# Nineteen side blocks instead of thirteen, and the x1 chain of row blocks 4 to 15 one visit later

### What is the reference?

```python
h = jnp.maximum(_layernorm(x, axis=-1), 0.0)      # x: 8192 x 128, float32
x1 = silu((adj @ h) @ W + b)                      # adj: 8192 x 8192, entries 0 or 1, float32
x2 = silu((adj @ x1) @ W + b)                     # W: 128 x 128
return x + x2
```

### What was edited?

Side blocks become nineteen, of rows 2 to 14: column 0 of rows 2 to 10 in phase 1 (nine visits instead of thirteen), columns 0 and 1 of rows 11 and 12 in phase 2, columns 0 to 2 of rows 13 and 14 in phase 3. A side block is no longer a `both` visit of its own row. All are taken by VectorE with the sum. The ten of phases 2 and 3 are counted by ScalarE at their visit; only those of phase 1 are loaded again late. Their sums gather over two or three visits in banks that are then free (`side_banks`). In phases 4 and later every place of the `x1` chain moves one visit on. The number of visits stays the same.

```diff
...
 SIDE_ROWS = tuple(range(2, RB - 1))
+SIDES_IN = {1: SIDE_ROWS[:9], 2: SIDE_ROWS[9:11], 3: SIDE_ROWS[11:]}
+SIDE_COLUMNS = {n: range(phase) for phase, rows in SIDES_IN.items() for n in rows}
+SIDE_PLACES = {2: ((0.12, 11, 0), (0.55, 11, 1), (0.65, 12, 0), (0.85, 12, 1)),
+               3: ((0.12, 13, 0), (0.3, 13, 1), (0.55, 13, 2), (0.65, 14, 0), (0.77, 14, 1), (0.9, 14, 2))}
 SIDES_FROM = 3
...
 LATE_ROWS = (2, 3)
-LATE_KINDS = ("side",)
 LATE_SLOTS = 4
...
         return {"neigh": -1, "z": -1, "bias": 0, "swish": 0, "low": 1}
-    return {"neigh": 1, "z": 2, "bias": 5, "swish": 5, "low": 8}
+    if phase < 4:
+        return {"neigh": 1, "z": 2, "bias": 5, "swish": 5, "low": 8}
+    return {"neigh": 2, "z": 3, "bias": 6, "swish": 6, "low": 9}
...
     runs = [[c for c in (2 * g, 2 * g + 1) if c >= row] for g in range(row // 2, GR)]
-    known = list(range(1 if row in SIDE_ROWS else 0, row))
+    known = list(range(len(SIDE_COLUMNS.get(row, ())), row))
     if row == 1 and SIDE_ROWS:
         order = [(1, c, kind_of(1, c)) for run in runs for c in run]
-        sides = [(n, 0, "side") for n in SIDE_ROWS]
-        mixed = order[:SIDES_FROM]
-        for k in range(max(len(order) - SIDES_FROM, len(sides))):
-            mixed += sides[k:k + 1] + order[SIDES_FROM + k:SIDES_FROM + 1 + k]
+        sides = [(n, 0, "side") for n in SIDES_IN[1]]
+        step = (len(order) - SIDES_FROM) / len(sides)
+        placed = [(k, v) for k, v in enumerate(order)]
+        placed += [(SIDES_FROM - 0.5 + k * step, v) for k, v in enumerate(sides)]
+        mixed = [v for _, v in sorted(placed)]
         return mixed + [(1, 0, "both")]
...
     placed += [((k + 0.6) / len(more), 2, k, [v]) for k, v in enumerate(more)]
+    placed += [(at, 3, n, [(n, c, "side")]) for at, n, c in SIDE_PLACES.get(row, ())]
     return [v for _, _, _, vs in sorted(placed) for v in vs]
...
-    return v.kind in LATE_KINDS or v.kind in ("pack", "lone") and v.row in (0,) + LATE_ROWS
+    return v.kind == "side" and v.phase == 1 or v.kind in ("pack", "lone") and v.row in (0,) + LATE_ROWS
...
 SIDES = [i for i, v in enumerate(VISITS) if v.kind == "side"]
+SIDE_ENDS = [i for i in SIDES if VISITS[i].c == SIDE_COLUMNS[VISITS[i].row][-1]]
...
             return buf.rearrange("p (a n) -> p a n", a=2)
+
+        def side_banks(n):
+
+            phase = len(SIDE_COLUMNS[SIDE_ROWS[n]])
+            if phase == 1:
+                return bank_first[0] if n % 2 else bank_again, bank_unit[n % 2]
+            return bank_again, bank_both[(phase + 1) % 2]
...
-                n, row = SIDES.index(i), VISITS[i].row
+                row = VISITS[i].row
+                n = SIDE_ROWS.index(row)
                 sc.wait_ge(side_first, n + 1)
-                nc.scalar.activation(parked(row), in_halves((bank_first[0] if n % 2 else bank_again)[:, :]),
+                nc.scalar.activation(parked(row), in_halves(side_banks(n)[0][:, :]),
                                      ACT.Copy, scale=UNSCALE).then_inc(side_parked, 1)
                 sc.wait_ge(visit_used, USED[i])
-                nc.scalar.activation(acc[:, row, :], bank_unit[n % 2][:, :], ACT.Copy, scale=UNSCALE)\
+                nc.scalar.activation(acc[:, row, :], side_banks(n)[1][:, :], ACT.Copy, scale=UNSCALE)\
                   .then_inc(side_copied, 1)
...
                     count(i)
-                if i - 2 in SIDES:
+                if i - 2 in SIDE_ENDS:
                     if i - 2 == SIDES[0]:
...
                     pe.wait_ge(neigh_copied, v.row - 1)
-                    if v.row == 2 and SIDES:
-                        pe.wait_ge(side_parked, len(SIDES))
+                    if v.row == 2:
+                        pe.wait_ge(side_parked, len(SIDES_IN[1]))
                 if v.kind in ("both", "side", "again"):
...
                     pe.wait_ge(both_taken, v.row - 2)
+                    pe.wait_ge(side_copied, SIDE_ROWS.index(max(SIDES_IN[min(v.row - 1, 3)])) + 1)
                 pe.wait_ge(vector_took, VECTOR_TOOK[i])
...
-                n, v = SIDES.index(i), VISITS[i]
+                v = VISITS[i]
+                n, columns = SIDE_ROWS.index(v.row), SIDE_COLUMNS[v.row]
+                begins, ends = v.c == columns[0], v.c == columns[-1]
+                apart = 2 if v.phase == 1 else 1
                 if n == 1:
                     pe.wait_ge(neigh_copied, 1)
-                if n >= 2:
-                    pe.wait_ge(side_parked, n - 1)
+                if n >= 2 and begins:
+                    pe.wait_ge(side_parked, n + 1 - apart)
                 pe.wait_ge(vector_took, VECTOR_TOOK[i])
-                for parts, bank in ((h_parts, bank_first[0] if n % 2 else bank_again), (x1_parts, bank_unit[n % 2])):
+                for parts, bank in zip((h_parts, x1_parts), side_banks(n)):
                     if parts is x1_parts:
                         pe.wait_ge(x1_ready, v.c + 1)
-                        if n >= 2:
-                            pe.wait_ge(side_copied, n - 1)
+                        if n >= 2 and begins:
+                            pe.wait_ge(side_copied, n + 1 - apart)
+                        if v.phase > 1 and begins:
+                            pe.wait_ge(both_taken, v.phase - 1)
                     for t in range(TPC):
...
                                                     f8ring[:, F8_SLOT[i], t * NB:(t + 1) * NB],
-                                                    start=t == 0 and part == 0, stop=t == TPC - 1 and part == 1)
-                    last.then_inc(side_first if parts is h_parts else visit_used, 1)
+                                                    start=begins and t == 0 and part == 0,
+                                                    stop=ends and t == TPC - 1 and part == 1)
+                    if parts is x1_parts:
+                        last.then_inc(visit_used, 1)
+                    elif ends:
+                        last.then_inc(side_first, 1)
...
                     pe.wait_ge(unit_added, n - 1)
-                elif SIDES:
-                    pe.wait_ge(side_copied, len(SIDES))
+                else:
+                    pe.wait_ge(side_copied, len(SIDES_IN[1]))
                 half = 0 if is_lone(row, chunks[0] // 2) else chunks[0] % 2
...
```

### What does the profiler show before the change?

How to read it: one execution, slowest core, us unless ns; L and a number is a source line. 1 busy time by engine, 2 the same in 40 slices (tenths; PEclk the granted TensorE clock), 3 DMA queues, 4 the chain that set the end, 5 groups by cost and what they waited for, 6 DMA issues and landing times.

```text
span 965.0 us, 12426 instructions
## 1 busy us (share of the span) xinstructions
PE 922.4 (96%) x4354; PEld 431.5 (45%) x4354; DVE 736.5 (76%) x1254; ACT 621.4 (64%) x903; POOL 0.2 (0%) x4
## 2 busy tenths in 40 slices
PE   2879999998999999999999999999999999999997
PEld 0334443444444444444444444444444444544554
DVE  7988889999999988978879798877878534343455
ACT  6947641159898886949586878585848246795711
POOL 0000000000000000000000000000000000000000
PEclk9899999999999999999999999999999999999999
DMA  9999999999999998979898999898989495998601
GB/s 381 398 421 420 421 420 420 422 421 420 406 406 398 410 378 325 405 304 380 313 376 355 387 363 405 338 365 347 376 296 361 192 372 210 421 405 346 259 23 57
DMA packets 48449, 340.73 MB, mean 353 GB/s; under 512 B 5376, under 2 KB 5888, under 8 KB 7808
## 3 DMA queue, kind: packets, MB, share of 16 engines
q1 hardware_dynamic: 48384, 339.89, 88.4%
HBM read 335.68 MB, written 4.19 MB: 352 GB/s over the span
## 4 chain that ended last, share of the span: by engine, by line
PE 80%; DMA 9%; DVE 8%; issue 2%; ACT 0%; DVEq 0%; SPq 0%
PE bank_first L1007 33%; PE bank_unit L1044 21%; PE bank_both L1014 18%; DMA adj_ring<-adj_dram 7%; DVE f_ring L698 3%; PE bank_again L1014 2%; PE bank_z L982 2%; DMA x_parts<-adj_dram 2%; DVE f_ring L693 1%; PE bank_unit L1034 1%; DVE unpacked L653 1%; DVE folded L715 1%; PE bank_again L1034 1%; PE bank_first L1034 1%; PE bank_first L982 1%
## 5 line engine op out<-in xcount | busy, mean ns | idle before, releaser
L1007 PE MATMUL bank_first<-f_ring,h_parts 128*128 128x512 fp8e4 x1944 | 502.4, 382 | 35.0 <-DVE h_parts L681 21.4
L693 DVE SCALAR_TENSOR_TENSOR f_ring<-adj_ring,columns 128x2048 fp8e4<-128x2048 f32 x140 | 318.3, 2287 | 36.5 <-PE bank_both L1014 26.9
L1007 PEld LDWEIGHTS bank_first<-f_ring,h_parts 128*128 128x128 f16 x1944 | 189.9, 99 | 270.1 <-issue 24.8
L512 ACT ACTIVATE signs<-adj_ring 128x2048 uint8<-128x2048 uint32 x126 | 239.9, 1904 | 74.2 <-DMA adj_ring<-adj_dram 73.2
L1014 PE MATMUL bank_both<-f_ring,x_parts 128*128 128x512 fp8e4 x856 | 254.6, 379 | 0.0
L1044 PE MATMUL bank_unit<-unpacked,x_parts 128*128 128x512 fp8e4 x992 | 219.7, 379 | 0.0
L520 ACT ACTIVATE signs<-adj_ring 128x1024 uint8<-128x1024 uint32 x172 | 192.1, 1120 | 14.8 <-DMA adj_ring<-adj_dram 13.5
L698 DVE TENSOR_SCALAR f_ring<-adj_ring 128x2048 fp8e4<-128x2048 f32 x122 | 148.3, 1221 | 24.2 <-PE bank_both L1014 12.8
L1044 PEld LDWEIGHTS bank_unit<-unpacked,x_parts 128*128 128x128 f16 x992 | 97.0, 98 | 113.7
L748 DVE TENSOR_SCALAR unpacked<-packed 128x128 uint32<-128x128 uint32 (+1 forms) x340 | 61.9, 253 | 88.9 <-PE bank_unit L1044 88.9
L1014 PEld LDWEIGHTS bank_both<-f_ring,x_parts 128*128 128x128 f16 x856 | 83.7, 98 | 101.0
(11 more groups left out here) (76 smaller groups left out, 355.1 us busy)
## 6 DMA issues: line engine op xcount, KB each, us to landing
adj_ring<-adj_dram SPq DMA_DIRECT2D x262, 1024.0 KB, 8.3
h_parts<-adj_dram SPq DMA_DIRECT2D x44, 1024.0 KB, 7.5
x_parts<-adj_dram SPq DMA_DIRECT2D x6, 1024.0 KB, 23.6
acc<-x_dram SPq DMA_DIRECT2D x4, 1024.0 KB, 9.9
adj_ring<-x_dram SPq DMA_DIRECT2D x1, 4096.0 KB, 12.0
out_dram<-adj_ring SPq DMA_DIRECT2D x15, 256.0 KB, 2.0
out_dram<-adj_ring SPq DMA_DIRECT2D x2, 128.0 KB, 1.8
w_sb<-w_dram SPq DMA_DIRECT2D x1, 64.0 KB, 20.7
```

The costliest lines, as they stand in the source:

```text
L512: nc.scalar.activation(signs[:, SCALAR_TOOK[i] % 2, :], words, ACT.Sign, accum_out=filled_direct[:, k:k + 1]).then_inc(scalar_took, 1)
L693: nc.vector.scalar_tensor_tensor(out=to, in0=word, scalar=1.0, in1=code.broadcast_to([P, CHUNK]), op0=ALU.is_equal, op1=ALU.mult, saturate ...
L1007: last = nc.tensor.matmul(bank_first[v.row % 2][:, :], part[:, v.c * TPC + t, :], adj_tile, start=i == FIRST_OF[v.row] and t == 0 and part ...
```

### What were the times without the change?

| | before |
|---|---|
| time, median of 3 (lowest to highest), us | 967.84 (967.46 to 968.15) |
| profiled execution: time, us | 966.79 |
| profiled execution: span, us | 965.0 |
| TensorE busy (matmuls), us | 922.4 (x4354) |
| VectorE busy, us | 736.5 |
| ScalarE busy, us | 621.4 |
| loads of adjacency blocks of 1 MB | 262 + 44 + 6 |
| chain that ended last | PE 80%, DMA 9%, DVE 8%, issue 2% |

### What happened to the run time?

About level: a run takes 0.33% less time than it did.

The changed kernel takes 965.12 us (median of 11 runs, 962.46 to 967.25) against 968.15 us (967.23 to 970.2): ratio 0.9967, interval 0.9958 to 0.9977, so about 3 us faster. The kernel before was timed again beside it, hence 968.15 us here and not the 967.84 of its three earlier runs. Timed a second time it took 964.88 us beside 969.77 us, ratio 0.9958 (0.9944 to 0.9972).

What follows compares the result with a forecast made beforehand. Loads were taken to bound the kernel until phase 4's end, TensorE's remaining work behind it. Net 6.0 us plus 1.36 from the shift made 7.4; less 1.5 for collisions, this gave 962.0 us, range 959.0 to 966.2.

Steps and rivals of the forecast that it cites:

- 7.4 us of gain: Whole kernel: 6.0 us net from filled waits in phases 2 to 4, plus phase 8's idle 1.36 us removed.
- 1.5 us for collisions: Phases 2 and 3: loads, VectorE and TensorE almost equally loaded, four slots not smoothing every collision; 1.5 us off, an estimate.
- The loads set the pace until the end of phase 4: Up to near 249 us: DMA at 420 GB/s, about 2.5 us a block, so TensorE waits in phases 2 to 4.
- Six blocks more by then: By the end of phase 4: 96 blocks given instead of 90, six more loads of 2.5 us, 15.0 us later.
- twelve groups of 8 matmuls done: By the end of phase 4: 12 more groups done at 1.75 us, 21.0 us falling away in phases 11 to 14.
- net 6.0: Phases 2 to 4: 21.0 us of matmuls removed against 15.0 us of loads added, 6.0 us gained.
- The shift of the x1 chain: Phase 8: one more block taken ahead ends VectorE's 2.62 us merge wait and TensorE's 1.36 us idling.
- VectorE as the limit: Phases 1 to 4: ten new side visits each delay loads about 0.9 us, near 971 us; slower outcome's chance 0.07.
- The four late loads saved: Late in the kernel: four loads vanish under a busy TensorE and bring nothing.

### Why was the prediction right in direction, and only about half of the gain came?

The forecast was 962.0 us, from 7.4 us of gain less 1.5 us for collisions; measured were 965.12, inside the range of 959.0 to 966.2 but near its upper end. The main cause of the measured outcome: moving side blocks (blocks visited early and used for both products) into the phases in which the loads set the pace does fill the time in which TensorE waited, but more than half of that gain was lost at a single visit. There VectorE did 1.84 us of other work (a low part of x1, 0.68, and an unpack, 1.16) ahead of the take (the conversion to float8) of the second side block of row 11, whose load had already landed. TensorE stood idle for 3.46 us, and its clock then fell to the lower level. With that other work placed behind the take the kernel took 962.37 us (ratio 0.9939 to the kernel before, 0.9922 to 0.9955), where the change as made has 0.9967 (0.9958 to 0.9977). By the traces, from the first side block to the issue of the last store, it is 5.52 us shorter than the kernel before, and the change as made 2.23.

- **The loads set the pace until the end of phase 4, near 249 us.** Right for the kernel before, where the loads moved 420 to 423 GB/s in every 20 us from 40 to 240 us and TensorE waited for blocks. In the changed kernel only in part: from 160 to 240 us TensorE was busy for 20.00 of every 20 us, and the loads moved 365, 394, 422 and 386 GB/s (401, 406, 418 and 384 with the other work behind the take). There the moved work filled TensorE completely, and the loads fell behind their pace; the sum had no such term. Behind the first visits of phase 5 TensorE had no idle row up to 950 us, as forecast.
- **Six blocks more by then, 15.0 us, and twelve groups of 8 matmuls done, 21.0 us; net 6.0.** That the moved work fills the waits was right, as the kernel with the other work behind the take shows: TensorE's waits from the first side block to the last block of phase 4 add up to 8.84 us before, 6.08 after, and 4.29 with that work moved. (A group of 8 starts 1.73 us behind the one before, so twelve are 20.7 us and the net is 5.7.) The last block of phase 4 should have started 15.0 us behind its old 245.46 us, at 260.5. It started at 265.45, or 264.8 with the 0.65 us taken off by which this execution was late at its first side block. With the other work behind the take it was 262.23, or 261.5. So some 4.3 us of the net gain were missing as the change was made, and 1.0 us with that work moved. The side blocks alone, without the shift of the x1 chain, were worth only about 1 us, ratio 0.9991 (0.9981 to 1.0001).
- **1.5 us taken off for collisions.** This is the step that failed, in size. I spread the collisions over two phases as a small estimate. They came as one hole at one visit, whose price could have been added up beforehand: the row of VectorE's instructions between two takes there is 1.23 (fold) + 0.68 + 1.16 + 2.28 us, which is 5.35 us, while TensorE has 1.73 us of work in the block before. (The load landed about 1.8 us before the take began; so with the other work moved, 1.78 us of the hole remain.) Measured, the hole of 3.46 us and the 1.5 us by which the matmuls behind it were slower come to 4.9 us, where 1.5 had been taken off. What remains of the hole hangs on when that load lands, which no row from before the change shows.
- **Not foreseen: the clock.** The 8 matmuls behind the 3.46 us of idleness took 3.21 us to the start of the next group instead of 1.73, at a granted clock of 0.62; in a second profiled execution it was 0.50. The Trainium skill ("TensorE: Matmul & The Clock Gate", Part 1) gives the two levels and says that an idle array falls back to the lower one; the trace agrees, with 0.62 and 0.50 over these 4 us. With 12 matmuls of no use in that hole the clock stayed at 1.00 and the traces were 2.1 and 3.1 us shorter in two pairs; the medians differed by 0.4 us only (964.88 and 964.45), with overlapping intervals, but they mix executions with a short and a long end, and like against like the difference is 2.0 and 2.7 us, an estimate.
- **The shift of the x1 chain (the steps that turn a finished row block into x1, in phases 4 and later one visit later), 1.4 us.** Half right. It removes VectorE's wait at the merges (30.2 us in the whole kernel before, 8.2 after) and with it TensorE's 1.36 us in phase 8. But in phase 5 both merges now stand right ahead of a take with a sum, and TensorE waits 0.85 us there. The shift alone took 968.21 us, ratio 0.9990 (0.9980 to 0.9999), about 1 us less than the kernel before.
- **VectorE as the limit, 971 us.** It did not come: VectorE was busy 15 to 19.8 of each 20 us between 140 and 260 us, and the hole is its order, not its total. The four late loads saved brought nothing that a trace shows; TensorE had no idle row between 300 and 900 us, as forecast.

### What carries over to other kernels?

Where one engine prepares blocks for another in order, the time between two finished blocks counts, not the busy share: add up what stands between two takes at the visits that get new work, and compare it with what the consumer still has in its slots. Filling waits by moving work forward pays as the difference of two sums (loads added, work removed); check it first by the start of one landmark block, which showed the missing 4.3 us more sharply than the total time. And a hole at TensorE can cost more than its own length (here 1.5 and 2.8 us more, at the lower clock), so it is worth closing before smaller ones.

### What did the runs show of the hardware?

- A wait of 3.46 us at TensorE was followed by a granted clock of 0.50 to 0.62 over the next 4 us in both profiled executions of the changed kernel, and of 0.57 with the side blocks alone. A wait of 1.78 us at the same visit was not followed by a step, nor was 0.87 us behind 12 added matmuls.
- Where TensorE is late, the loads slow down: in the two stretches of 20 us from 160 us they moved 420 GB/s each before, where TensorE still waited for blocks, 365 and 394 in the changed kernel, 401 and 406 with the other work behind the take, 402 and 407 with the matmuls added. TensorE was busy all the time in the last three, and VectorE waited for it (1.79 us before one take of the changed kernel). So the hole with its slow matmuls took about 36 and 12 GB/s, and the rest of the fall came without it.
- The end of the span follows the issue of the last store by a short or a long distance: 2.6 us before (962.42 to 965.0) and with the other work behind the take (957.63 to 960.2), 4.3 and 4.8 us for the changed kernel (960.84 to 965.1, 961.07 to 965.9), 4.5 with the side blocks alone (961.87 to 966.4), 4.4 with the shift alone (961.86 to 966.3). With the matmuls added it was 4.4 us in one trace (958.28 to 962.7) and 2.6 in the other (957.82 to 960.4), so it is not the kernel's. About 2 us of noise lie there; what causes them was not tried.
